# Output products as 64x64 tiles over two units, and channel norms that read centred values from PSUM

**Profiler page.** How to read it: one execution, slowest core, us unless ns; L and a number is a source line. 1 busy time by engine, 2 the same in 40 slices (tenths; PEclk the granted TensorE clock), 3 DMA queues, 4 the chain that set the end, 5 groups by cost and what they waited for, 6 DMA issues and landing times. The chain is left out here.

```text
span 898.0 us, 26898 instructions
## 1 busy us (share of the span) xinstructions
PE 811.1 (90%) x10538; PEld 477.2 (53%) x10538; DVE 606.5 (68%) x1392; ACT 673.9 (75%) x1278; POOL 501.0 (56%) x603
## 2 busy tenths in 40 slices
PE   6789999999999799799999999997998889838996
PEld 2256666666666433476767767765333344323342
DVE  3658888888878311387888878885113996778348
ACT  4568888988887766588898898877665746745667
POOL 5078887887887100588788878873650777000000
PEclk9999999999999799699999999999898999978999
DMA  3000000000000000000000000000100000000003
GB/s 107 1 2 3 3 3 3 3 3 4 3 3 2 1 1 1 2 3 4 2 3 3 4 3 3 4 3 3 57 0 1 1 1 0 1 1 0 1 21 123
DMA packets 4068, 8.61 MB, mean 10 GB/s; under 512 B 834, under 2 KB 3112, under 8 KB 3944
## 3 DMA queue, kind: packets, MB, share of 16 engines
q1 hardware_dynamic: 3944, 6.90, 2.3%
HBM read 3.68 MB, written 3.21 MB: 8 GB/s over the span
## 5 line engine op out<-in xcount | busy, mean ns | idle before, releaser
L753 POOL TENSOR_TENSOR at_prob<-at_prob,at_mx 98x784 f32<-98x784 f32 x128 | 192.3, 1502 | 89.5 <-DVE at_mx L665 89.3
L660 DVE TENSOR_TENSOR at_prob<-at_ps_s,table 98x784 f32<-98x784 f32 x128 | 124.8, 975 | 82.6 <-PE at_ps_s L457 81.7
L575 ACT ACTIVATE at_prob<-at_prob 98x784 f32<-98x784 f32 x128 | 109.3, 854 | 25.4 <-POOL at_prob L753 22.1
L457 PE MATMUL at_ps_s<-k_bd,q_bd 64*98 64x196 f32 x1024 | 118.7, 350 | 8.3 <-DVE X L700 3.1
L665 DVE TENSOR_REDUCE at_mx<-at_prob 98x16 f32<-98x784 f32 x128 | 122.7, 959 | 0.1
L580 ACT ACTIVATE at_probT<-at_ps_t 98x784 f32<-98x784 f32 x128 | 105.3, 823 | 15.5 <-PE at_ps_t L486 14.6
L486 PE MATMUL at_ps_t<-common,at_prob 98*98 98x98 f32 x1024 | 113.3, 254 | 0.0
L731 POOL TENSOR_TENSOR k_bd<-at_k_sb,common 128x392 f32<-128x392 f32 x128 | 108.9, 851 | 0.0
L457 PEld LDWEIGHTS at_ps_s<-k_bd,q_bd 64*98 64x98 f32 x1024 | 76.8, 163 | 37.3 <-issue 25.9
L486 PEld LDWEIGHTS at_ps_t<-common,at_prob 98*98 98x98 f32 x1024 | 87.8, 128 | 15.5 <-ACT at_prob L575 0.3
L737 POOL TENSOR_SCALAR X<-X,folded_pb 128x392 f32<-128x392 f32 (+2 forms) x34 | 40.9, 1207 | 90.0 <-PE at_ps_t L521 90.0
(11 more groups left out here) (213 smaller groups left out, 1443.0 us busy)
## 6 DMA issues: line engine op xcount, KB each, us to landing
out<-res SPq DMA_DIRECT2D x14, 224.0 KB, 2.0
block_w<-in_blocks SPq DMA_DIRECT2D x2, 485.5 KB, 4.0
pat<-in_patches SPq DMA_DIRECT2D x12, 56.0 KB, 2.6
ew<-in_ew SPq DMA_DIRECT2D x1, 512.0 KB, 4.3
tail_w<-in_tail_w SPq DMA_DIRECT2D x1, 475.5 KB, 3.3
table<-in_biases SPq DMA_DIRECT2D x2, 150.1 KB
ew<-in_ew SPq DMA_DIRECT2D x1, 256.0 KB, 4.4
common<-in_common SPq DMA_DIRECT2D x1, 204.0 KB, 2.7
```

The costliest lines, as they stand in the source:

```text
L457: last = nc.tensor.matmul(ps_s[0:PAIR, h, f * QH * TOK:(f + 1) * QH * TOK], q_bd[s % 2][r, f, :, :].rearrange("p i q -> p (i q)"), k_bd[s ...
L575: nc.scalar.activation(e, e, ACT.Exp).then_inc(exp_ready, 1)
L660: nc.vector.tensor_tensor(prob[s % 2][:], ps_s[0:PAIR, :, SCORES].rearrange("p h (f x) -> p h f x", f=2), own, ALU.add).then_inc(biased, 1)
L753: nc.gpsimd.tensor_tensor(scored, scored, mx[s % 2][:].unsqueeze(2).to_broadcast([PAIR, 2 * NH, TOK]), ALU.subtract).then_inc(shifted, 1)
```

**Old kernel.**

| | before |
|---|---|
| median of 3 runs | 900.25 us |
| the profiled execution's own time | 899.89 us |
| its span in the profile | 898.0 us |
| TensorE busy, of the span | 811.1 us (90%) |
| ScalarE busy | 673.9 us (75%) |
| VectorE busy | 606.5 us (68%) |
| GpSimd busy | 501.0 us (56%) |
| mean granted TensorE clock | 0.955 |

**Task.**

```python
h = h + mixer(layernorm(h))
h = h + ffn(layernorm(h))

def mixer(u):                       # h has 3137 tokens per image
    # state (x, z) runs over the tokens, one recurrence per channel
    y = z_t of: x' = s*x - dt*s*a*z + dt*s*Bu ;  z' = dt*s*x + s*z + dt*dt*s*Bu,   Bu = u @ W_B.T + b_B
    x = (y @ W_C.T + b_C) + (u @ W_D.T + b_D)
    x = gelu(x, approximate=False)
    return x * sigmoid(x) + u

def ffn(x):                         # two experts per image, then a norm with gain and bias
    out = weighted sum over the top two experts of (gelu(x @ W1 + b1) @ W2 + b2)
    return (out + x - mean) * rsqrt(var + eps) * gamma + beta
```

**Modification.** The mixer's output products of two units are formed together. Each 128x128 block diagonal product of a unit becomes two products with a 64x64 diagonal block. The four of a pair are laid on the four quadrants: the first unit's halves go to their own output partitions, and the second unit's halves are crossed. The Gelu of a crossed unit is two instructions of 64 partitions each, which put the halves back. In `channel_norm` the product with ones and the subtraction are replaced by one product with a centring matrix into a ring of four PSUM banks, from which the square and the finish read. Arguments of `channel_norm` that no caller used are removed.

```diff
 channel_norm, TensorE:
-                        wait(pe, centred_ready, k - 1)
-                        nc.tensor.matmul(ps_mean[q % 2][:, 0:n], ones, src[:, ds(at, n)], start=True, stop=True).then_inc(mean_ps, 1)
+                        wait(pe, done, k - 3)
+                        nc.tensor.matmul(ps_c[q][:, 0:n], con("centre"), src[:, ds(at, n)], start=True, stop=True).then_inc(cen_ps, 1)
...
 channel_norm, ScalarE:
-                        act.wait_ge(centred_ready, k + 1)
+                        act.wait_ge(cen_ps, k + 1)
                         wait(act, var_ps, k - 3)
-                        nc.scalar.activation(square[q][:, 0:n], centred[q][:, 0:n], ACT.Square).then_inc(square_ready, 1)
+                        nc.scalar.activation(square[q][:, 0:n], ps_c[q][:, 0:n], ACT.Square).then_inc(square_ready[q % 2], 1)
...
 channel_norm, VectorE:
-                    if is_live(k):
-                        at, n = extent(k)
-                        dve.wait_ge(mean_ps, k + 1)
-                        wait(dve, done, k - 3)
-                        nc.vector.tensor_tensor(centred[q][:, 0:n], src[:, ds(at, n)], ps_mean[q % 2][:, 0:n], ALU.subtract).then_inc(centred_ready, 1)
...
-                        finish(dve, k - 2, v, at, n, centred[v], rstd[v], done, inner, stored)
+                        finish(dve, k - 2, v, at, n, ps_c[v], rstd[v], done, inner, stored)
...
 mixer, TensorE:
+                def product_pair(j, k):
+
+                    wait(pe, act_ready, turn[k] - 3)
+                    if turn[k] < 6:
+                        pe.wait_ge(u_ready, UNITS)
+                    for weight, moving, there in (("DBD", u_cols, None), ("CBD", cx, cx_ready), ("CBD", cz, cz_ready)):
+                        if there is cx_ready:
+                            pe.wait_ge(cx_ready, k)
+                        if there is cz_ready:
+                            pe.wait_ge(cz_ready, k + 1)
+                        for g in range(2):
+                            for x, half in ((j, g), (k, 1 - g)):
+                                at, r = unit(x)[0], slice(C * g, C * g + C)
+                                last = nc.tensor.matmul(ps_c[turn[x] % 4][C * half:C * half + C, 0:CH], tw(weight)[r, r], moving[r, at:at + CH],
+                                                        start=there is None, stop=there is cz_ready, skip_group_check=True)
+                    last.then_inc(y_ps, 2)
...
-                    for j in products[k]:
-                        product(j)
+                    if len(products[k]) == 2:
+                        product_pair(*products[k])
+                    else:
+                        for j in products[k]:
+                            product(j)
...
 mixer, ScalarE:
-                    nc.scalar.activation(act[i % GROUP][:, 0:n], ps_c[i % 4][:, 0:n], ACT.Gelu, bias=powers.bCD[:]).then_inc(act_ready, 1)
+                    for to, of in (((0, C), (C, C + C)), ((C, C + C), (0, C))) if k in crossed else (((0, P), (0, P)),):
+                        ins = nc.scalar.activation(act[i % GROUP][slice(*to), 0:n], ps_c[i % 4][slice(*of), 0:n], ACT.Gelu, bias=powers.bCD[slice(*of)])
+                    ins.then_inc(act_ready, 1)
```

More of the change, by code:

```diff
@@ L915, in _, with channel_norm @@
             clear_spent(nc)
-def channel_norm(nc, name, src, con, finish, product=None, after_product=None, on_pool=None, out_dma=None, setup=None):
+def channel_norm(nc, name, src, con, finish, out_dma=None):
     with ExitStack() as ctx:
@@ L926, in channel_norm @@
         sem = lambda nm: ctx.enter_context(nc.semaphore(f"{name}_{nm}"))
-        centred = [sb(f"centred{i}", [P, CH]) for i in range(4)]
         square = [sb(f"square{i}", [P, CH]) for i in range(4)]
@@ L931, in channel_norm @@
         eps = sb("eps", [P, 1])
-        ps_mean = [pb(f"ps_mean{i}", [P, 512]) for i in range(2)]
+        ps_c = [pb(f"ps_c{i}", [P, 512]) for i in range(4)]
         ps_var = [pb(f"ps_var{i}", [P, 512]) for i in range(2)]
-        ps_x = [pb(f"ps_x{i}", [P, 512]) for i in range(2)]
         eps_set = sem("eps_set")
-        mean_ps = sem("mean_ps")
-        centred_ready = sem("centred_ready")
-        square_ready = sem("square_ready")
+        cen_ps = sem("cen_ps")
+        square_ready = [sem(f"square_ready{i}") for i in range(2)]
         var_ps = sem("var_ps")
@@ L942, in channel_norm @@
         done = sem("done")
-        extra_ps = sem("extra_ps")
-        extra_done = sem("extra_done")
         inner = sem("inner")
         stored = [sem(f"stored{i}") for i in range(4)]
-        ones = con("mean_ones")
         is_live = lambda k: live(k, NCH + 1)
@@ L959, in step @@
                         v = (q - 1) % 4
-                        pe.wait_ge(square_ready, k)
+                        pe.wait_ge(square_ready[v % 2], (k - 1) // 2 + 1)
                         wait(pe, ln_ready, k - 2)
[L962 to L969, removed]
+                        nc.tensor.matmul(ps_var[v % 2][:, 0:n], con("mean_ones"), square[v][:, 0:n], start=True, stop=True).then_inc(var_ps, 1)
+                chunks(pe, step, NCH + 1)
             @block.scalar
@@ L998, in _ @@
                 nc.vector.memset(eps[:], EPS).then_inc(eps_set, 1)
-                if setup is not None:
-                    setup(dve)
                 def step(k, q):
-                    if is_live(k):
-                        at, n = extent(k)
-                        dve.wait_ge(mean_ps, k + 1)
-                        wait(dve, done, k - 3)
-                        nc.vector.tensor_tensor(centred[q][:, 0:n], src[:, ds(at, n)], ps_mean[q % 2][:, 0:n], ALU.subtract).then_inc(centred_ready, 1)
                     if is_live(k - 2):
@@ L1011, in step @@
                         dve.wait_ge(rstd_ready, k - 1)
-                        finish(dve, k - 2, v, at, n, centred[v], rstd[v], done, inner, stored)
[L1013 to L1026, removed]
+                        finish(dve, k - 2, v, at, n, ps_c[v], rstd[v], done, inner, stored)
+                chunks(dve, step, NCH + 2)
             if out_dma is not None:
@@ L1137, in mixer @@
         turn = {j: i for i, j in enumerate(order)}
+        paired = [p for p in products if len(p) == 2]
+        crossed = {p[1] for p in paired}
         with nc.Block() as block:
```

**Outcome.** New time over old: 0.9932, so faster.

The changed kernel takes 894.37 us (893.95 to 894.91, 4 runs) against 901.01 us for the kernel before (900.04 to 902.16, 4 runs). The ratio is 0.9932, with a 95% interval of 0.9917 to 0.9947: 0.7% faster. The profiled execution took 894.91 us, with a span of 893.0 us.

A forecast was written before the change was run, and what follows sets the result against it. TensorE was taken to limit the mixer's output products, then VectorE's recurrence, with ScalarE becoming the limit in both norms. Terms of 4.5 + 4 + 2 + 1.2 - 1 = 10.7 us gave 889.5 us, range 885.5 to 894.5 us.

The forecast's parts named there:

- Four 64x64 tiles cost about one full product: Mixer's output products on TensorE: four tiles take 0.85 us at 2.4 GHz, a pair of units 2.6 instead of 4.6 us.
- VectorE's idling goes: Mixer's output products: the 4.3 us that VectorE, carrying the recurrence, sits idle between 723 and 757 us disappear.
- The recurrence becomes the limit: Mixer's output products: TensorE's step falls to 3.4 us, so VectorE's recurrence at about 4.1 us a step limits.
- mostly in its waits: Mixer, ScalarE: a second half Gelu for six units, about 3.8 us, falls mostly in time ScalarE spends waiting.
- 4.5 us for the mixer: Mixer's end: it comes 4 to 5 us earlier, entered in the sum as 4.5 us.
- The pace of the final norm: Second norm: from 1.92 us a chunk to ScalarE's 1.59 us, about 4 us off over 14 chunks.
- The pace of the first norm: First norm, which mixes both paces: ScalarE becomes the limit at 1.59 us a chunk, about 2 us off.
- 0.6 us less filling in each norm: Both norms: each loses 0.6 us of filling, entered in the sum as 1.2 us.
- the 1 us that the forecast took back: Starts at the lower clock and ScalarE reading PSUM may take back 1 us of the gain.
- The rival, that tiles don't hold the clock at 2.4 GHz: Mixer's output products: a step takes about 6.6 us, kernel about 905 us; strongest way to slower, slower given 0.07.

**Why the prediction was right in its direction and too large in its size.**

The forecast was 889.5 us, 10.7 us below the kernel before; the measured gain is 6.6 us (901.01 to 894.37 us, ratio 0.9932, 0.9917 to 0.9947), and 7.3 us by the stages that the change touches, in one profiled execution of each kernel. The time lies at the very edge of the range, 885.5 to 894.5 us. **The gain comes from the two channel norms, where a chunk was paced by VectorE at 1.92 us in the final norm and is now paced by ScalarE at 1.57 us: they shrank by 4.1 and 1.4 us. The output products as tiles relieved TensorE but moved the end of the mixer by only 1.9 us, since a loop between ScalarE and TensorE's PSUM banks (the buffers that products are accumulated in) took its place as the limit; with the norms changed and the full products kept, the kernel took 893.14 us (ratio 0.9910, 0.9884 to 0.9937), as fast as the whole change.**

- **Four 64x64 tiles cost about one full product: right.** The forecast had 0.85 us at 2.4 GHz; in the changed kernel four tiles take 0.93 to 0.98 us from the first start to the last end, and follow each other by 0.75 to 0.8 us. TensorE's busy time in 34.4 us of the output products fell to 26.05 us, from 33.53 us of 34.
- **VectorE's idling goes: right, and worth less than thought.** From the start of the last unit's normalisation to the end of the last scan it was 33.7 us before (722.78 to 756.51 us) and is 30.6 us now (725.12 to 755.68 us), 3.2 us less. A step of the recurrence took 3.9 to 4.2 us, as forecast. But the mixer ended only 1.9 us earlier, so the scans weren't what ended last.
- **"The recurrence becomes the limit" and the second half Gelu being "mostly in its waits": the step that failed.** The forecast let VectorE's recurrence set the pace once TensorE was relieved, and let ScalarE's added 3.8 us of half Gelu vanish in its idle time. It took 4.5 us for the mixer and got 1.9 us, as it didn't follow the order in which the banks come free. A pair waits for two of four banks. The groups of four Gelu and four Silu began with the small unit of the class tokens, so that every second pair straddled two groups, and the Gelu that frees its second bank stood behind two table loads of 1.28 us and four Silu. TensorE waited 1.94 and 3.23 us for it and then ScalarE waited for TensorE. With that one product moved, and nothing else, the output stage took 37.5 us instead of 40.4 and the kernel 888.62 us (ratio 0.9855, 0.9829 to 0.9881): 4.8 us off the mixer as it was before. That is the size of the forecast, but not by its mechanism: of the 2.9 us against the changed kernel 1.1 us come from a lighter last group behind the last table load, and what ended last was still ScalarE, whose last Gelu started 4 us after the last scan ended. With one Gelu instruction for a crossed unit instead of two, which leaves out putting the halves back, the stage took 37.6 us: 2.8 us less for 3.8 us of Gelu left out, so the half Gelu was for the most part not in ScalarE's waits. Both shorten the same loop, whose turn was 10.0 us, from one straddling pair to the next, against 10.5 us by TensorE's work before; both also spare the last pair the lower clock. Full products in the new order took 43.5 us, so the tiles are needed for it as well. The Trainium skill states in TensorEngine Tiling (Array Packing), Performance Considerations, PSUM Bottleneck, that tiling makes TensorE faster but not the emptying of PSUM, which may become the bottleneck (it says so of a fourfold speedup). The trace agrees, with the addition that the order of the emptying counted and not only its sum: ScalarE was busy for just 20.99 of the 34.4 us.
- **The pace of the final norm: right.** It was to fall from 1.92 to 1.59 us a chunk, with ScalarE as the limit in place of VectorE, and fell to 1.57 us. The stage shrank by 4.1 us, 33.9 to 29.9 us.
- **The pace of the first norm: right; its gain: too large.** Over twelve chunks the pace fell from 1.72 us (770.10 to 790.77 us) to 1.57 us (771.03 to 789.87 us), 1.8 us in all. But the stage gained only 1.4 us, where 2.6 us were forecast with the filling.
- **0.6 us less filling in each norm: missed.** The first Ln came 4.4 us after the stage's start before and 4.9 us after it now in the first norm, and 4.4 and 4.3 us in the final one. The first variance product stands behind two centring products, which take 1.5 us each at 1.2 GHz, so a part of the subtraction that went had been hidden behind TensorE: at equal granted clocks the first Ln came only 0.15 to 0.4 us sooner with the new norms than with the old (5.1 and 4.9 us at 0.50 with tiles in the mixer, 4.4 and 4.0 us at 0.63 with full products). In the first norm the clock outweighed that: it was 0.50 in the first 4 us, against 0.63 before, as TensorE had idled for 6.5 us and not 3.8. With full products in the mixer and the new norms this norm took 27.4 us, not 28.3; with unread products in the idle stretch, 27.6 us. The Trainium skill states in TensorE: Matmul & The Clock Gate, Part 1: The HAM clock gate, that an idle engine goes to 1.2 GHz and a busy one to 2.4 GHz. The trace agrees: a full product took 1.70 us of two passes at a granted clock of 0.50 and 0.92 us at 1.00. Of the 1 us that the forecast took back for the lower clock and for ScalarE reading PSUM, the clock took 0.9 us of the first norm; the reading cost nothing, as a Square takes 0.53 to 0.54 us from PSUM and took 0.56 to 0.58 us from SBUF, the on-chip memory, before.
- **The rival, that tiles don't hold the clock at 2.4 GHz: no, in the main.** Pair after pair ran at 0.93 to 0.98 us an operand. The first pair began at the lower clock, behind 4.2 us of idling, as the full products had before it. Within the stage the clock fell only where TensorE had waited 3.2 us, and that cost 1.4 us on one pair; with unread products in that wait, the output stage took 39.6 instead of 40.4 us. The reading behind the rival, that the first stage of the kernel runs its tiles at 1.2 GHz, fits their length: four tiles took 1.77 us there and take 1.77 us here at a granted clock of 0.50. The profile itself gives 1.00 for that first stage, which the length of the rows contradicts.

In short, the sum of the forecast was 4.5 us for the mixer and 6.2 us for the norms; the measured terms are 1.9 us and 5.4 us. The mixer's term is the one that was mis-sized.

**What to carry to other kernels.**

When a tuned stage is bound by one engine, and a change halves that engine's work, write down for the new order which instruction frees each buffer and what stands ahead of it on its engine. Sums of work against idle time miss this: with the same instructions, one small product moved was worth 2.9 us here once the tiles were in place, more than the 1.9 us that the tiles had brought, and nothing without them. Work that now comes in units of two wanted a grouping of its consumer that is aligned to two.

An engine that is done sooner, while its stage is not, idles longer, and the next stage can start at its lower clock: here TensorE idled 6.5 us instead of 3.8 ahead of the first norm, which cost that norm 0.7 to 0.9 us.

**What the runs showed of the hardware that had not been expected.**

The same code ahead of the mixer's output products brought them to their start at 720.2 to 725.7 us in eight profiled executions, 5.5 us apart. Of this, 2.4 us lie between the kernel's start and the mixer's first product (682.1 to 684.5 us), and 3 us in the mixer's first chunks. The final norm of one and the same code took 28.5 to 28.6 us where the granted clock of its first 4 us was 1.00, and 29.8 to 29.9 us where it was 0.57; the experts ahead of it took 68.7 us in all of these. One kernel by itself, the one with a single Gelu for a crossed unit, took 886.86 to 893.56 us in four executions, at mean granted clocks from 0.960 to 0.951. So a difference of 1 or 2 us in one execution's span of this kernel is not the change's, and stages had to be compared with stages.
